# A new timetable for the extra work of a batch, and the overflow mark of the rounded weights made by GpSimd in one operation

**Trace summary.** One profiled execution on the slowest core, in us unless ns is written; L12 is line 12 of the kernel. 1 busy time (PEld: TensorE's weight loads), 2 busy tenths in 40 slices (PEclk: granted clock), 3 DMA queues, 4 the chain that ended last, 5 costly groups with the idle time before them and its releaser, 6 DMA issues.

```text
span 1561.6 us, 23442 instructions
## 1 busy us (share of the span) xinstructions
PE 1481.1 (95%) x8304; PEld 570.0 (37%) x8304; DVE 1047.9 (67%) x1853; ACT 922.3 (59%) x1678; POOL 736.0 (47%) x747
## 2 busy tenths in 40 slices
PE   5999999999999999999999999799999999999996
PEld 2222222222222222222223222255555555555553
DVE  5888888788788788788788878632534525345243
ACT  4587878787787787787877877722222232222221
POOL 3263746665574664763854842543323323233232
PEclk9999999999999999999999999999999999999998
DMA  6232233333332332323232233512010210102010
GB/s 168 70 78 78 62 90 77 103 83 80 101 84 79 104 79 79 104 75 85 80 98 65 76 86 99 153 48 95 27 55 28 81 55 27 55 27 79 31 54 27
DMA packets 95532, 118.00 MB, mean 76 GB/s; under 512 B 23988, under 2 KB 54708, under 8 KB 95412
## 3 DMA queue, kind: packets, MB, share of 16 engines
q1 hardware_dynamic: 95416, 116.51, 26.1%
HBM read 52.45 MB, written 21.50 MB: 47 GB/s over the span
## 4 chain that ended last, share of the span: by engine, by line
PE 69%; POOL 12%; issue 6%; SPq 4%; DVE 4%; ACT 3%; DMA 2%; POOLq 0%; DVEq 0%; ACTq 0%
PE ring L1581 21%; PE side L1152 13%; PE down_sums L1595 11%; PE contexts L1236 9%; PE scores L1220 7%; PE maxima_scores L1197 4%; POOL qkT L706 2%; DVE maxima L998 2%; POOL y L698 2%; POOL denominators L664 1%; SPq L483 1%; POOL ctxT_high L674 1%; POOL qkT L704 1%; POOL ctx_raw L676 1%; POOL denominators L672 1%
## 5 line engine op out<-in xcount | busy, mean ns | idle before, releaser
L998 DVE TENSOR_REDUCE maxima<-maxima_scores 128x1 f32<-128x512 f32 x1024 | 654.0, 681 | 118.1 <-PE maxima_scores L1197 112.8
L890 ACT ACTIVATE probs<-scores 128x512 f32<-128x512 f32 x1024 | 553.7, 602 | 155.7 <-PE scores L1220 152.5
L1220 PE MATMUL scores<-q_stack,k_stack 64*128 64x512 f16 x1024 | 316.4, 382 | 33.0 <-ACT probs L890 23.4
L1197 PE MATMUL maxima_scores<-k_stack,q_stack 64*128 64x512 f16 x1024 | 319.5, 382 | 9.3 <-DVE maxima L998 6.0
L1431 POOL TENSOR_TENSOR fuse_low<-fuse,fuse_high 128x512 fp32r<-128x512 f32 x96 | 137.7, 1434 | 358.5 <-ACT fuse_high L1459 358.5
L1236 PE MATMUL contexts<-probs,v_around_ones 128*32 128x512 f32 x2048 | 273.6, 606 | 5.3 <-ACT ctx_raw L831 1.8
L1521 DVE SCALAR_TENSOR_TENSOR fuse<-ring,up_scale,gate 128x512 f32<-128x512 f32 x96 | 72.1, 751 | 302.3 <-PE ring L1581 287.5
L1459 ACT CAST fuse_high<-fuse 128x512 fp32r<-128x512 f32 x96 | 59.4, 619 | 259.0 <-PE down_sums L1595 235.2
L1220 PEld LDWEIGHTS scores<-q_stack,k_stack 64*128 64x128 f16 x1024 | 62.8, 94 | 354.6 <-ACT probs L890 256.1
L1595 PE MATMUL down_sums<-down_q,fuse_high 128*128 128x512 f32 x380 | 164.7, 434 | 0.0
L1595 PE MATMUL down_sums<-down_q,fuse_low 128*128 128x512 f32 x380 | 148.9, 392 | 0.0
(11 more groups left out here) (229 smaller groups left out, 2215.4 us busy)
## 6 DMA issues: line engine op xcount, KB each, us to landing
q_stack<-qkT SPq DMA_DIRECT2D x192, 64.0 KB, 2.0
k_stack<-qkT SPq DMA_DIRECT2D x192, 64.0 KB, 2.0
x_rows<-in_L_attn_hidden_states SPq DMA_DIRECT2D x8, 1024.0 KB, 5.5
x_residual<-in_L_attn_hidden_states SPq DMA_DIRECT2D x32, 256.0 KB, 3.1
middle_rows<-y SPq DMA_DIRECT2D x32, 256.0 KB, 3.3
x_rows_ffn<-middle_rows SPq DMA_DIRECT2D x8, 1024.0 KB, 5.6
x_residual_ffn<-middle_rows SPq DMA_DIRECT2D x8, 1024.0 KB, 7.9
out_rows<-y_ffn SPq DMA_DIRECT2D x32, 256.0 KB, 2.2
```

The costliest lines, as they stand in the source:

```text
L890: act.activation(probs[:, n % 2, j, :], work[(b * (GH * STEPS) + GH * n + j) % RING][:], ACT.Exp, scale=float(D) ** -0.5).then_inc(p_full, 1)
L998: dve.tensor_reduce(maxima[:, g % 2, at:at + 1], bank[:], AX.X, ALU.max).then_inc(rot_free, 1)
L1197: mm = pe.matmul(bank[:], q_st[half, s, qc * P:qc * P + P], k_st[half, s, :], start=True, stop=True)
L1220: mm = pe.matmul(work[i % RING][:], k_st[half, s, c * P:c * P + P], q_st[half, s, :], start=True, stop=True)
```

**Timings so far.**

- time, median of 3: 1567.02 us (1564.76 to 1567.43)
- profiled execution, its own time: 1563.45 us
- its span: 1561.6 us
- TensorE matmul busy: 1481.1 us (95%)
- VectorE busy: 1047.9 us (67%)
- ScalarE busy: 922.3 us (59%)
- GpSimd busy: 736.0 us (47%)
- largest shares of the chain that ended last: PE 69%, POOL 12%, issue 6%, SPq 4%, DVE 4%, ACT 3%

**Task.**

```python
x = x + _layernorm(_L0_attn_ref(_layernorm(x), Wq, bq, Wk, bk, Wv, bv, Wo, bo))
x = x + _layernorm(_L0_ffn_ref(_layernorm(x), gate_w, up_w, down_w, gate_s, up_s, down_s))
...
def _quantized_matmul(x, w, scale):
    wq = w.astype(jnp.float8_e4m3fn).astype(x.dtype)      # overflow becomes NaN
    return jnp.einsum('bsi,io->bso', x, wq) * scale
```

**Modification.** The steps at which several pieces of extra work are done are other ones. In the rounding jobs, the rounding constant is made by GpSimd and no longer by VectorE. ScalarE's product and GpSimd's subtraction are replaced by one GpSimd operation with two multiplications, by 1.1 * 2^119 and by zero. The last stage of a job now stands at the head of a step of GpSimd, ahead of the split of q and k, and no longer at its end; a job may run over into the next batch. In all batches but the last, the last two residual additions go from step 28 to step 26.

```diff
--- before.py
+++ after.py
@@ -291,8 +291,9 @@
 
 
     MAXIMA = NH * T
-    XT_AT = (11, 12, 14, 16)
-    Y_STATS_AT = (8, 18, 19, 20)
+    XT_AT = (12, 14, 15, 16)
+    X_NORM_AT = (7, 9, 13, 14)
+    Y_STATS_AT = (8, 16, 18, 19)
     X_STATS_AT = (2, 3, 4, 5)
     OTOTAL = 12
     BIAS_AT = (11, 12, 13, 14)
@@ -390,8 +391,8 @@
         s = g % SETS
         return slice(s * 2, s * 2 + 2)
 
-    MAGIC_AT, SUM_AT, BIG_AT, ROUND_AT, STORE_AT = (
-        (0, 6, 10, 22, 26), (1, 7, 11, 23, 29), (2, 8, 12, 24, 30), (5, 9, 13, 25, 31), (6, 10, 14, 26, 31))
+    MAGIC_AT, SUM_AT, ROUND_AT, STORE_AT = (
+        (0, 6, 10, 14, 26), (1, 7, 12, 15, 30), (5, 9, 14, 18, 32), (6, 10, 15, 20, 33))
     gate_w, up_w, down_w = ffn_weights
     I = gate_w.shape[1]
     gate_d = nc.dram_tensor("gate_rounded", [H, I], F16, kind="Internal").ap()
@@ -407,14 +408,14 @@
     magic = sem("w_magic_ready")
     summed = sem("w_summed")
     rounded = sem("w_rounded_ready")
-    big = sem("w_overflow_ready")
     not_number = sem("w_not_number_ready")
     quant = sem("w_quantised")
     quant_out = sem("w_quantised_out")
 
     def job_at(steps, b, n):
 
-        j = b * len(steps) + steps.index(n) if n in steps else len(jobs)
+        back, at = (1, n + STEPS) if n + STEPS in steps else (0, n)
+        j = (b - back) * len(steps) + steps.index(at) if at in steps and b >= back else len(jobs)
         return j if j < len(jobs) else None
 
     turns.close()
@@ -567,7 +568,7 @@
                     load_residual(b, 3)
                     send_rows(b, 0)
                     send_rows(b, 1)
-                if n == 30 and b:
+                if n == (30 if last else 27) and b:
                     send_rows(b, 2)
                     send_rows(b, 3)
                 j = job_at(STORE_AT, b, n)
@@ -678,6 +679,8 @@
             pool.tensor_tensor(cT_l[:, o, :], ctx_raw[:, o % 2, :], cT_h[:, o, :], ALU.subtract).then_inc(c_l, 1)
 
         def weight_sum(j):
+            pool.wait_ge(power, j + 1)
+            pool.tensor_scalar(w_magic, w_magic, 2.0 ** -6, 1.5 * 2.0 ** 20, ALU.max, ALU.mult).then_inc(magic, 1)
             pool.wait_ge(magic, j + 1)
             w_raw = w_raws[j % 2]
             pool.tensor_tensor(w_raw, w_raw, w_magic, ALU.add).then_inc(summed, 1)
@@ -685,8 +688,8 @@
             pool.tensor_tensor(w_raw, w_raw, w_magic, ALU.subtract).then_inc(rounded, 1)
 
         def weight_round(j):
-            pool.wait_ge(big, j + 1)
-            pool.tensor_tensor(w_magic, w_magic, w_magic, ALU.subtract).then_inc(not_number, 1)
+            pool.wait_ge(rounded, j + 1)
+            pool.tensor_scalar(w_magic, w_raws[j % 2], 1.1 * 2.0 ** 119, 0.0, ALU.mult, ALU.mult).then_inc(not_number, 1)
             pool.wait_ge(not_number, j + 1)
             if j:
                 pool.wait_ge(quant_out, j * 16)
@@ -715,6 +718,9 @@
         def turn(b, last):
             for n in range(STEPS):
                 before = side_end(b, n - 1)
+                j = job_at(ROUND_AT, b, n)
+                if j is not None:
+                    weight_round(j)
                 if before and before[0][0] in "qk":
                     parts(before[1], before[0])
                 if n == 2 and b:
@@ -726,14 +732,14 @@
                     inverse_std("in", b + 1)
                 if n == (12 if last else 10):
                     times_reciprocal(b * O, 0)
-                if n == 16:
+                if n == 17:
                     normalise(b * O, 0, side_at[("o", T - 1), b] + 1 if b else None)
-                if n == 21 and b:
+                if n == 20 and b:
                     moments("out", b - 1)
                     inverse_std("out", b - 1)
-                if n == 20:
+                if n == 21:
                     times_reciprocal(b * O + 1, 1)
-                if n == 21:
+                if n == 22:
                     normalise(b * O + 1, 1, None)
                 if n == 24 and b:
                     add_residual(b, 0)
@@ -741,7 +747,7 @@
                 if last and n == 27:
                     pool.wait_ge(ffn.ln_step["in"], AGGR)
                     pool.tensor_tensor(ffn.norms["in"]["rstd"][:], ffn.norms["in"]["varpe"][:], minus_half[:], ALU.pow).then_inc(ffn.ln_rstd["in"], 1)
-                if n == (27 if last else 28) and b:
+                if n == (27 if last else 26) and b:
                     add_residual(b, 2)
                     add_residual(b, 3)
                 if n == (28 if last else 26):
@@ -751,9 +757,6 @@
                 j = job_at(SUM_AT, b, n)
                 if j is not None:
                     weight_sum(j)
-                j = job_at(ROUND_AT, b, n)
-                if j is not None:
-                    weight_round(j)
 
         for b in range(0, B - 1):
             turn(b, False)
@@ -883,7 +886,8 @@
                 if before:
                     side_high(before[1], before[0], side_at[before])
                 inverted = {2: b * O - 1, 12 if last else 10: b * O, 20: b * O + 1, 28 if last else 26: b * O + 2}.get(n, -1)
-                refined = {3: b * O - 1, 13 if last else 11: b * O, 21: b * O + 1, 29 if last else 27: b * O + 2}.get(n, -1)
+                turned = {2: b * O - 1, 12 if last else 10: b * O, 21: b * O + 1, 28 if last else 26: b * O + 2}.get(n, -1)
+                refined = {3: b * O - 1, 13 if last else 11: b * O, 22: b * O + 1, 29 if last else 27: b * O + 2}.get(n, -1)
                 act.wait_ge(pv_done, PV0 + b * STEPS + n - 1)
                 for j in range(GH):
                     act.wait_ge(st_full, b * (GH * STEPS) + GH * n + j + 1)
@@ -892,20 +896,16 @@
                         invert(inverted, inverted % O)
                     if j == 1 and refined >= 0:
                         refine(refined, refined % O)
-                    if j == 3 and inverted >= 0:
-                        invert_back(inverted)
+                    if j == 3 and turned >= 0:
+                        invert_back(turned)
                 if n % 8 == 0 and b * O + n // 8:
                     contexts_odd(b * O + n // 8 - 1)
                 if n % 8 == 4:
                     contexts_even(b, n // 8)
-                if 7 <= n < 7 + T and not last:
-                    normalise("in", x_rows, xn_ready, b + 1, n - 7)
+                if n in X_NORM_AT and not last:
+                    normalise("in", x_rows, xn_ready, b + 1, X_NORM_AT.index(n))
                 if 22 <= n < 22 + T and b:
                     normalise("out", y, yn_ready, b - 1, n - 22)
-                j = job_at(BIG_AT, b, n)
-                if j is not None:
-                    act.wait_ge(rounded, j + 1)
-                    act.mul(w_magic, w_raws[j % 2], 1.1 * 2.0 ** 119).then_inc(big, 1)
                 if last and n >= STEPS - T:
                     p = rot_at[("f", n - STEPS + T), b]
                     toks = slice((n - STEPS + T) * P, (n - STEPS + T) * P + P)
@@ -1121,8 +1121,6 @@
                     if j:
                         dve.wait_ge(quant, j)
                     dve.tensor_scalar(w_magic.bitcast(I32), w_raws[j % 2].bitcast(I32), 0x7F800000, None, ALU.bitwise_and).then_inc(power, 1)
-                    dve.wait_ge(power, j + 1)
-                    dve.tensor_scalar(w_magic, w_magic, 2.0 ** -6, 1.5 * 2.0 ** 20, ALU.max, ALU.mult).then_inc(magic, 1)
 
         for b in range(0, B - 1):
             turn(b, False)
```

**Predicted.** TensorE was taken to set the pace in the attention part, with only its gaps to win: 1567 - 10 (ScalarE) - 4 (timetable) + 2 (job ends ahead of splits) = 1555 us, range 1545 to 1565 us.

**Outcome.** Change in run time: +0.79%.

The changed kernel takes 1579.0 us in the median of 4 runs (1575.7 to 1582.4), against 1567.09 us before (the median of 4 runs, one more than above): a ratio of 1.0079, with a 95% interval of 1.0054 to 1.0105. It is slower by 12 us, where 12 us less had been forecast.

A forecast was written before the change was run, and what follows sets the result against it.

The forecast's parts named there:

- TensorE sets the pace and only its gaps can be won: Attention part: TensorE busy 114.81 of 120 us around one batch, so only some 35 to 40 us in all can be won.
- the last split of k, and with it the next batch's row maxima, lands earlier: Residual additions at step 26: maxima transfer about 1 us earlier in each of seven batches, of which some 4 us stay.
- ScalarE loses 35 us of products and waits: ScalarE's list: 23 us of products and 12 us of waits for GpSimd go, winning some 10 us at TensorE.
- The place that the forecast took as its example: 4 us window at 532, TensorE busy 2.66 us only, taken to show ScalarE's work holding up TensorE.
- GpSimd's scalar forms take 1.0 to 2.0 us each: Rounding jobs: estimate for 512 columns, twice a job, in place of the 1041 ns subtraction; 128 columns took 609 ns.
- GpSimd has room for it: GpSimd is busy for 71.61 of 120 us, so it was said to have room for longer rounding jobs.
- the end of a job ahead of the split at steps 5 and 9: GpSimd's list: a job's end now precedes the split of q or k, charged with 2 us in all.
- The adverse case: Scalar forms 2 us each, step 5's k split 2 us late every batch, TensorE waiting eight times: 1572 us; slower 0.08.

**Why the prediction was wrong.**

The forecast was 1555 us, 12 us faster; measured was 1579.0 us, 12 us slower. The main cause of the loss: the last two residual additions of a batch were moved from step 28 to step 26 of GpSimd's list, while the loads of their rows stayed at step 25 of SyncE's queue, behind ten other transfers. GpSimd waits for the rows (9.8 to 11.2 us in each of six batches), the product of the denominators with the reciprocals waits behind the additions, ScalarE's refinement waits for that product (32.7 us in all, 5.3 before) with the exponentials behind it, and TensorE stands still for 3.3 to 4.1 us in each of six batches. With these two loads moved ahead in the queue and nothing else changed, the kernel took 1547.61 us, 31 us less than with the change as it is; with the additions moved alone in the old kernel, it took 1575.41 us against 1566.06. In the trace with the loads ahead, the four steps of the stall are 33.5 us shorter in these six batches, and the whole span is 32.7 us shorter.

Point by point:

- That TensorE sets the pace and only its gaps can be won: right. The fastest kernel of the study is 18 us below the one before, out of the 35 to 40 us of gaps that were counted. That no new gaps would be opened was never argued.
- That with the two additions at step 26 the last split of k, and with it the next batch's row maxima, lands earlier, at no cost: this is the step that failed. It looked at what stood behind the additions at step 28 and not at what they wait for at step 26, nor at what stands behind them there. The loads may be issued only after the first two additions, which end at 512.9 us in the batch shown, and their place in the queue is after the transfers of the contexts and the maxima, where they are issued at 520.6 us. The gain it did name is real and was taken too small: steps 30 to 1, behind the additions, are 2.0 to 2.4 us shorter per batch and not 1 (in six batches, not seven), with the additions moved alone and in the changed kernel, 13 us in six batches. It was outweighed by the 5.2 to 6.2 us lost in steps 26 to 29.
- That ScalarE loses 35 us of products and waits, of which about 10 us come back: the mechanism was right and the size too small. The rounding's new operations alone took the kernel from 1566.06 to 1550.26 us, so 16 us net of what GpSimd pays for them. In its trace, 8.7 us of the 13.4 us between the spans of the two profiled executions lie in steps 22 to 25, 1.5 us in each of six batches. The place that the forecast took as its example, TensorE's gap in the 4 us from 532 us of the kernel before, hardly gave anything: the steps around it (30 to 1 of the next batch) are only 0.3 us shorter, since there TensorE then stands 1.9 us for the transfer of the row maxima. That gap went when the additions moved. TensorE's idle time ahead of the scores fell from 33.0 to 22.9 us, of that its waits for exponentials from 23.4 to 8.6 us, while those for the transfer of the maxima rose from 5.7 to 13.3 us.
- That GpSimd's scalar forms take 1.0 to 2.0 us each: one took 1929 ns, the other 622 to 646 ns. Together, 2.6 us replace a subtraction of 1041 ns. That GpSimd has room for it was right: with the new rounding alone the kernel became faster.
- That the end of a job ahead of the split at steps 5 and 9 costs 2 us in all: too small. With the new timetable, but the additions and their stores put back, the kernel took 1557.24 us, 7 us more than with the new rounding on the old timetable, and TensorE's wait for the row maxima was 25.9 us against 13.3. Steps 6 to 9 are 1.2 to 1.7 us longer there in each of seven batches, 9.5 us in all, of which other steps give some back. The traces show the late split in this place: in one batch both kernels have the row maxima of a group ready at 433.3 to 433.4 us, but the split of k begins at 432.66 us, behind a job's end, and not at 430.92, SyncE's queue spreads k 1.7 us later, and the maxima behind it are issued at 438.97 us and not at 437.24; TensorE then stands 1.55 us. No run moves only the job's end back.
- The adverse case, 1572 us by a late split at step 5, came nearer to the time than the forecast. Its wait is there, but the one that made the change a loss is another.

Taken one after the other, the kernels that ran split the difference: the new rounding 16 us less; the rest of the timetable, with the loads early enough, 3 us less (1547.61 against 1550.26); the late loads 31 us more; 12 us more in sum. The sum comes out by the way it is split and proves nothing by itself.

Part of the 31 us is the clock. After the stall shown (TensorE busy for 0.94 us from 524 to 528 us), the stretch from 528 to 532 us had a granted clock of 0.58, and the 4 us behind the other five stalls one of 0.50 to 0.62. The mean granted clock over the whole execution was 0.984, against 0.992 before and 0.990 with the loads ahead. As an estimate, that is at most some 10 us of missing clock between the changed kernel and the one with the loads ahead (0.006 of 1578 us), and the six stalls are 22.9 us; together they are about what the four steps lost. In the Trainium skill's "TensorE: Matmul & The Clock Gate", Part 1, the clock gate's default state is the throttled one, at half of 2.4 GHz, and activity releases it; by that rule a stall that lets the clock fall costs more than its own length, and the trace agrees, with 15 matmuls in the 4 us after it and 25 in the next 4 us.

**What to carry to other kernels.**

When an operation is moved forward in an engine's list, look up each wait it has and when that wait is met today, also where it is met long before and so shows in no table of idle time; then look at who waits for what stands behind it. A load belongs as far ahead in its queue as its slot allows: here ten transfers of 0.6 to 0.7 us ahead of it were worth 31 us in six batches. And when a change has several parts, price each alone: one part here gave 16 us, another took 31.

**What the runs showed of the hardware.**

- On GpSimd, a scalar operation with two steps over 128x512 float32 takes 622 to 646 ns as (multiply, multiply), the time of a plain cast (610 ns), but 1929 ns as (max, multiply). The two differ in their first step, in their data, and in where they write, L683 in place. Two-operand forms mostly take 1270 ns; the old subtraction of a tile from itself took 1041 ns. The same (max, multiply) in place took VectorE 668 ns in the kernel before:

```profile
L1125 DVE TENSOR_SCALAR channel_shift_bits<-channel_shift_bits 128x512 f32<-128x512 f32 x36 | 24.0, 668 | 1.2
```

The Trainium skill's "GPSIMD Engine Reference", section 4.1, has GpSimd about twice as slow as VectorE for elementwise operations with two inputs, and roughly at line rate for those with one. For (multiply, multiply) that agrees with 622 to 646 ns; for (max, multiply), with one input too, GpSimd took 2.9 times as long as VectorE, and the measurement decides. Which of the differences makes it slow wasn't tried.
- A stall of TensorE of 3.3 to 4.1 us was followed by a stretch near half clock each time in the changed kernel. In the kernel with the additions moved alone, the six stalls are 2.7 to 3.5 us, and five of them are followed by a granted clock of 0.50 to 0.61. The one with the full clock behind it isn't the shortest: it is the stall of 2.79 us that ends at 529.2 us, while one of 2.72 us that ends at 650.8 us was followed by 0.61. The 4 us behind each:

```profile
529.20:533.20 4.00, 3.90 (x28) 1.02 (x30) 2.10 (x4) 3.44 (x7) 3.84 (x4) 1.00 0.29 74
650.80:654.80 4.00, 4.00 (x18) 0.78 (x19) 1.65 (x3) 2.36 (x6) 3.84 (x4) 0.61 0.20 45
```

The batch with the full clock is the one whose steps 26 to 29 lost only 3.1 us, where the others lost 4.3 to 6.3. So a stall of 2.7 to 2.8 us cost 3.1 us or 4.3 to 4.6, and its length alone didn't decide which.
